# Sums of probabilities in cross-attention: contiguous adds on two engines in place of strided reductions

### Which function is being tuned?

```python
x = x + _L0_xattn_ref(_layernorm(x), ctx_1024, ctx_1024, WQ, WK, WV, WO, bO)   # the change is here
x = x + _L0_attn_ref(_layernorm(x), ...)
x = x + _L0_ffn_ref(_layernorm(x), ...)

def _L0_xattn_ref(Q, K, V, WQ, WK, WV, WO, bO):
    q = (Q @ WQ).reshape(N, ql, HEADS, DK)          # N 8, ql 64, HEADS 16, DK 64
    k = (K @ WK).reshape(N, kl, HEADS, DK)          # kl 1601
    v = (V @ WV).reshape(N, kl, HEADS, DV)
    compat = jnp.einsum('nqhk,nlhk->nhql', q, k) / math.sqrt(DK)
    weights = jax.nn.softmax(compat, axis=3)
    attn = jnp.einsum('nhqk,nkhv->nqhv', weights, v).reshape(N, ql, HEADS * DV)
    return attn @ WO + bO
```

### Which lines change?

The two reductions of a group on VectorE become adds of whole pairs of key tiles, 128x512 each: `add_first` adds pairs 0+1, then 2, then 3 into `sum_a`. GpSimd adds pairs 4+5 into `sum_b` and the last tile onto it (`add_last`), behind the group's low parts. `add_all` on VectorE adds `sum_a` and `sum_b`, then the two halves into `psum_c`, which has one buffer in place of two; it stands behind the shifts of the next group. The third add of a group stands in front of the next group's maxima. The first shift of a group waits for GpSimd's adds. Apart from that, ScalarE evicts the first context transposes of a group before the last two exponential units of the group before, not after them. Three small buffers move to share the space of `mb`.

```diff
-    sum2 = sb("sum2", [P, 2, QW])
-    psum_c = sb("psum_c", [P, 2, QW])
+    sum_a = sb("sum_a", [P, 2, QW])
+    sum_b = sb("sum_b", [P, 2, QW])
+    psum_c = sb("psum_c", [P, QW])
...
-            def add_up(g):
-
-                pool.wait_ge(part_sums, 2 * g + 2)
-                pool.tensor_tensor(sum2[0:JR, 1, :], sum2[0:JR, 1, :], pf[0:JR, JF, :], ALU.add).then_inc(sum_all, 1)
-                pool.wait_ge(sum_all, g + 1)
-                pool.tensor_tensor(psum_c[:, g % 2, :], sum2[:, 0, :], sum2[:, 1, :], ALU.add).then_inc(sum_ready, 1)
+            def add_last(g):
+
+                if g:
+                    pool.wait_ge(sum_ab, g)
+                pool.tensor_tensor(sum_b[:], pair(pf, 4), pair(pf, 5), ALU.add).then_inc(sum_b_step, 1)
+                pool.wait_ge(sum_b_step, 2 * g + 1)
+                pool.tensor_tensor(sum_b[0:JR, 0, :], sum_b[0:JR, 0, :], pf[0:JR, JF, :], ALU.add).then_inc(sum_b_step, 1)
...
             def group(g):
                 if g >= 2:
                     ot_copy(g - 2)
+                units = ct_units(g)
+                for b, n in units[:1]:
+                    ct_split_hi(b, n)
                 if g:
                     exps(g - 1, 5)
                     exps(g - 1, 6)
-                for b, n in ct_units(g):
+                for b, n in units[1:]:
                     ct_split_hi(b, n)
...
-            def part_sum(g, h):
-
-                dve.wait_ge(exp_done, NBK * g + 3 * h + 3)
-                dve.tensor_reduce(sum2[:, h, :], pf[:, 6 * h:6 * h + 6, :].rearrange("p j n -> p n j"), AX.X, ALU.add
-                                  ).then_inc(part_sums, 1)
+            def add_first(g, i):
+
+                dve.wait_ge(exp_done, NBK * g + i + 1)
+                if i > 1:
+                    dve.wait_ge(sum_a_step, 3 * g + i - 1)
+                elif g:
+                    dve.wait_ge(sum_ready, g)
+                dve.tensor_tensor(sum_a[:], pair(pf, 0) if i == 1 else sum_a[:], pair(pf, i), ALU.add
+                                  ).then_inc(sum_a_step, 1)
+
+            def add_all(g):
+                dve.wait_ge(sum_a_step, 3 * g + 3)
+                dve.wait_ge(sum_b_step, 2 * g + 2)
+                dve.tensor_tensor(sum_a[:], sum_a[:], sum_b[:], ALU.add).then_inc(sum_ab, 1)
+                dve.wait_ge(sum_ab, g + 1)
+                dve.tensor_tensor(psum_c[:], sum_a[:, 0, :], sum_a[:, 1, :], ALU.add).then_inc(sum_ready, 1)
 
             def shift(g, i):
 
                 if i == 0:
                     dve.wait_ge(mb_ready, g + 1)
                     if g:
-                        dve.wait_ge(sum_ready, g)
+                        dve.wait_ge(sum_b_step, 2 * g)
...
             def group(g):
                 if g:
                     units = ct_units(g)
+                    add_first(g - 1, 3)
                     maxima(g, 0)
                     if g >= 2:
                         heads(g - 2)
                     if units:
                         ct_split_lo(*units[0])
                     maxima(g, 1)
-                    part_sum(g - 1, 1)
                     if units:
                         ct_split_lo(*units[1])
                     maxima(g, 2)
...
                 for i in range(5, NBK):
                     shift(g, i)
-                part_sum(g, 0)
+                if g:
+                    add_all(g - 1)
+                add_first(g, 1)
+                add_first(g, 2)
```

More of the change, by code:

```diff
@@ L70, in perceiver_layer @@
     warm = sb("warm", [P, 8])
-    colmax = sb("colmax", [P, 2, 2 * NT])
-    colsum = sb("colsum", [P, 2, 2 * NT])
-    colinv = sb("colinv", [P, 2, 2 * NT])
     m2 = sb("m2", [P, 2, QW])
     mq = sb("mq", [P, 2])
+    mb_at = place[0]
     mb = sb("mb", [P, QW])
+    colmax, colsum, colinv = (sb(name, [P, 2, 2 * NT], at=mb_at + n * 16 * NT)
+                              for n, name in enumerate(("colmax", "colsum", "colinv")))
     rb = sb("rb", [P, P])
     oT = sb("oT", [P, KD, QW])
-    sum2 = sb("sum2", [P, 2, QW])
-    psum_c = sb("psum_c", [P, 2, QW])
+    sum_a = sb("sum_a", [P, 2, QW])
+    sum_b = sb("sum_b", [P, 2, QW])
+    psum_c = sb("psum_c", [P, QW])
     base = place[0]
@@ L189, in perceiver_layer @@
             sem("s_filled"), sem("run_max"), sem("mx_filled"), sem("mq_ready"), sem("bc_filled"), sem("mb_ready"))
-        shifted, exp_done, lo_done, part_sums, sum_all, sum_ready = (
-            sem("shifted"), sem("exp_done"), sem("lo_done"), sem("part_sums"), sem("sum_all"), sem("sum_ready"))
+        shifted, exp_done, lo_done, sum_a_step, sum_b_step, sum_ab, sum_ready = (
+            sem("shifted"), sem("exp_done"), sem("lo_done"), sem("sum_a_step"), sem("sum_b_step"), sem("sum_ab"),
+            sem("sum_ready"))
         av_half, av_done, ot_copied, sm_filled, rb_ready, wv_filled, heads_done = (
@@ L444, in _ @@
                     split_lo(b, 1)
-                add_up(g)
+                add_last(g)
                 if g == NG - 4:
@@ L854, in add_y @@
                 dve.tensor_tensor(xs[:, i, :], ps[:, Y_BANK[n][i], 0:D], xs[:, i, :], ALU.add).then_inc(x_ready, 1)
-            part_sum(NG - 1, 1)
+            add_first(NG - 1, 3)
             dve.wait_ge(xb_ready, NI)
@@ L861, in _ @@
             ln_last(1, 0)
+            add_all(NG - 1)
             add_y(0, 1)
@@ L1064, in sums @@
                     ins = pe.matmul(ps[lo:lo + DH, SMB, 0:P].rearrange("p (t q) -> p t q", t=2), ones[:],
-                                    psum_c[:, g % 2, :].rearrange("p (t e q) -> p t e q", t=2, e=2)[:, :, e, :],
+                                    psum_c[:].rearrange("p (t e q) -> p t e q", t=2, e=2)[:, :, e, :],
                                     start=True, stop=True)
```

### What does the profiler show before the change?

One profiled execution on the slowest core, in us unless ns is written; L12 is line 12 of the kernel. 1 busy time (PEld: TensorE's weight loads), 2 busy tenths in 40 slices (PEclk: granted clock), 3 DMA queues, 4 the chain that ended last, 5 costly groups with the idle time before them and its releaser, 6 DMA issues.

```text
span 916.5 us, 17623 instructions
## 1 busy us (share of the span) xinstructions
PE 836.2 (91%) x7322; PEld 808.3 (88%) x7322; DVE 701.8 (77%) x992; ACT 380.5 (42%) x774; POOL 424.7 (46%) x360
## 2 busy tenths in 40 slices
PE   7999988999899989998999989999998989999878
PEld 6899988998899889988998989898998989988778
DVE  5887777777778677778777687878777887688885
ACT  4544443443333343344444433444444324265542
POOL 4344456444643484448444664465445967250000
PEclk9999999999999999999999999999999999999999
DMA  8100001000200010001000020002100004040000
GB/s 261 73 2 1 1 1 72 2 1 2 72 1 1 2 62 11 1 2 45 30 1 1 1 72 1 1 2 73 46 30 1 1 1 138 17 134 1 2 1 24
DMA packets 14767, 27.36 MB, mean 30 GB/s; under 512 B 2776, under 2 KB 12768, under 8 KB 13664
## 3 DMA queue, kind: packets, MB, share of 16 engines
q1 hardware_dynamic: 14400, 25.97, 8.4%
q10 hardware_dynamic: 288, 0.26, 0.1%
HBM read 25.71 MB, written 0.52 MB: 29 GB/s over the span
## 4 chain that ended last, share of the span: by engine, by line
PE 54%; DVE 27%; ACT 10%; issue 9%; DMA 0%; SPq 0%; DVEq 0%; ACTq 0%
PE ps L1091 23%; PE ps L1042 17%; PE ps L988 6%; DVE sum L760 6%; ACT pr L522 4%; DVE m L740 4%; ACT pf L523 3%; DVE rb L775 2%; DVE ctxA L729 2%; DVE m L750 2%; PE ps L1034 2%; DVE heads L906 1%; DVE ctxB L729 1%; ACT ctxs L531 1%; DVE m L744 1%
## 5 line engine op out<-in xcount | busy, mean ns | idle before, releaser
L412 POOL TENSOR_TENSOR pr<-pf,pr 128x512 fp32r<-128x512 f32 (+1 forms) x224 | 264.7, 1223 | 224.1 <-ACT pf L523 224.1
L1091 PE MATMUL ps<-pr,ctxs 128*128 128x256 f32 (+1 forms) x2496 | 326.6, 288 | 0.3 <-DVE q L719 0.3
L1091 PEld LDWEIGHTS ps<-pr,ctxs 128*128 128x128 f32 (+1 forms) x2496 | 310.7, 194 | 2.3 <-DVE q L719 0.6
L760 DVE TENSOR_REDUCE sum<-pf 128x256 f32<-128x1536 f32 x64 | 189.9, 2968 | 30.8 <-ACT pf L523 30.8
L1042 PE MATMUL ps<-qp,ctxA 128*128 128x256 f32 x1536 | 209.1, 287 | 0.0
L1042 PEld LDWEIGHTS ps<-qp,ctxA 128*128 128x128 f32 x1536 | 191.0, 190 | 2.2
L770 DVE TENSOR_TENSOR pf<-ps,mb 128x512 f32<-128x512 f32 (+1 forms) x224 | 129.5, 644 | 56.3 <-ACT mb L514 56.3
L522 ACT ACTIVATE pr<-pf 128x512 fp32r<-128x512 f32 (+1 forms) x224 | 132.6, 592 | 70.2 <-PE ps L1091 69.5
L1042 PE MATMUL ps<-qp,ctxB 128*128 128x256 f32 (+1 forms) x960 | 124.1, 287 | 31.7 <-DVE ctxA L729 18.1
L514 ACT ACTIVATE mb<-ps 128x256 f32<-128x256 f32 x32 | 12.3, 385 | 335.8 <-PE ps L1057 335.8
L1042 PEld LDWEIGHTS ps<-qp,ctxB 128*128 128x128 f32 (+1 forms) x960 | 116.9, 182 | 36.0 <-DVE ctxA L729 21.0
(11 more groups left out here) (107 smaller groups left out, 845.1 us busy)
## 6 DMA issues: line engine op xcount, KB each, us to landing
raw<-in_ctx_dram SPq DMA_DIRECT2D x8, 1536.0 KB
WKs<-in_L_xattn_WK_dram SPq DMA_DIRECT2D x4, 256.0 KB, 7.3
WQs<-in_L_xattn_WQ_dram SPq DMA_DIRECT2D x4, 256.0 KB, 7.5
WVs<-in_L_xattn_WV_dram SPq DMA_DIRECT2D x1, 1024.0 KB, 11.3
WOs<-in_L_xattn_WO_dram SPq DMA_DIRECT2D x1, 1024.0 KB, 5.5
nat<-in_L_attn_q_w_dram SPq DMA_DIRECT2D x1, 1024.0 KB, 5.9
nat<-in_L_attn_k_w_dram SPq DMA_DIRECT2D x1, 1024.0 KB, 9.8
nat<-in_L_attn_v_w_dram SPq DMA_DIRECT2D x1, 1024.0 KB, 11.9
```

What stands on the lines that cost most here:

```text
L412: pool.tensor_tensor(pair(pr[:, 1, :, :], i), pair(pf, i), pair(pr[:, 0, :, :], i).bitcast(F32), ALU.subtract).then_inc(lo_done, 1)
L760: dve.tensor_reduce(sum2[:, h, :], pf[:, 6 * h:6 * h + 6, :].rearrange("p j n -> p n j"), AX.X, ALU.add).then_inc(part_sums, 1)
L1091: ins = pe.matmul(ps[:, OB, k * QW:(k + 1) * QW], ctxs[0:r, j, c, k * P:(k + 1) * P], pr[0:r, a, j, :], start=(j == 0 and a + c == 0), sto ...
```

### How long did it take before?

| | |
|---|---|
| median of 3 runs | 918.82 us (912.8 to 924.75) |
| profiled execution, its own time | 918.28 us |
| its span | 916.5 us |
| TensorE matmul (PE) busy | 836.2 us, 91% |
| VectorE (DVE) busy | 701.8 us, 77% |
| ScalarE (ACT) busy | 380.5 us, 42% |
| GpSimd (POOL) busy | 424.7 us, 46% |
| `part_sum`, L760, 64 reductions | 189.9 us busy, 2968 ns each |
| `low_part`, L412, 224 subtractions | 264.7 us busy |

### What was predicted before the run?

The kernel was taken as bound by a loop through its engines, closing over VectorE's maxima. Waits of 31 x 3 = 93 us, less perhaps 10 us from the evictions, made about 1000 us, range 895 to 1050.

### Did it help?

Run time went up by 11.4%.

The changed kernel takes 1023.1 us (median of 4 runs, 1021.43 to 1023.63) against 916.91 us for the kernel before on the same chip. The ratio is 1.1144, with a 95% interval from 1.1065 to 1.1223: 11% slower. The profiled execution has a span of 1021.8 us, against 916.5 us before.

The account below looks back on a forecast made before the run.

Parts of the forecast that it names:

- the mechanism: VectorE's adds with both inputs in SBUF stand beside GpSimd's subtractions: 3.15 us in place of 0.42 us.
- three subtractions: In the kernel before, the 3.15 us operation was said to end only after three back-to-back GpSimd subtractions had gone by.
- in every group: VectorE stands from 444.0 until GpSimd's six low parts end at 450.4; TensorE waits some 3 us per group, 31 x 3 = 93 us.
- turns at about 1 us each: Milder case: VectorE gets turns between low parts but pays about 1 us for each; time near 920 us, no separate chance.
- the forecast 7: In the group read, VectorE's maxima start 7 us later than 447.3, after the stand and the adds.
- the saved work: Reductions of 3.05 and 2.88 us leave VectorE, adds of about 3.1 us come: 2.8 us less work per group.
- 31.6 us of TensorE's waits for the evictions: TensorE waits 18.1 + 13.5 us for the context evictions; the change was to relieve these waits.
- about 885 us without contention: Time expected from less VectorE work and earlier evictions alone, before counting adds that stand beside GpSimd.
- The earlier ScalarE eviction: ScalarE's earlier context eviction was to help with TensorE's eviction waits of 18.1 + 13.5 us; no separate size given.

### Why was the prediction right, and where it was right by luck?

**The main cause.** The change replaces VectorE operations with one SBUF input (reductions) by operations with two (adds) and puts them beside GpSimd's subtractions, which read SBUF as well. Such an add waits while a GpSimd instruction reads SBUF. The changed kernel took 1023.1 us against 916.9; with reductions in the very places of the adds, the same order and split of the tiles and nearly the same waits, it took 899.9 us. With GpSimd's low parts turned into constants, which read nothing, it took 855.0 us (the kernel before took 911.4 us on the chip of these two runs), and its 128x512 adds fell from about 1.5 us to 0.69. The Trainium skill, page "SBUF — State Buffer", section "Who interferes with whom", states that a VectorE instruction with two SBUF inputs contends with a GpSimd instruction that reads SBUF, not with one that only writes it. By that rule the constants free VectorE and the reductions never wait; the measured 0.69 us and psum_c's reduction of 2.0 to 2.08 us in all 32 groups agree.

**The direction and the size of the time.** The prediction said slower, about 1000 us, within 895 to 1050, with 65% for slower. 1023.1 us lies in the range. It read the mechanism from the kernel before, where one maximum with two SBUF inputs took 0.42 us alone and 3.15 us beside GpSimd. That reading was right in kind. The GpSimd instructions that passed in that row were the rest of a 128-row subtraction, its 65-row piece and a 65-row addition, not three subtractions.

**How the loss is spread.** The prediction had VectorE stand through GpSimd's whole run in every group, with 3 us lost in each of 31 groups, 93 us. The step that failed is this "in every group". The kernel before had shown it already. The 3.15 us were the longest of seven such stands in the cross-attention, the others took 2.0 to 2.2 us, and in three of the seven the maximum (L750) was let in behind the first subtraction. In one of the three it ended 0.3 us after GpSimd's second piece, of 65 rows, had begun at 338.07 us:

```profile
334.62 4.10 POOL L407 TENSOR_TENSOR ctxs<-raw,ctxs 128x1536 fp32r<-128x1536 f32 x2
336.35 2.06 DVE L750 TENSOR_TENSOR m<-m 128x256 f32<-128x256 f32 x1
```

In the changed kernel, in 24 of the 31 intervals between groups (from one group's copy of its maximum to the next), VectorE was let in behind each low part. Adds took 1.3 to 1.6 us there, and the intervals grew by 1.5 us each, 35.8 us together. In the seven intervals behind a batch's first group the 128x256 add stood 12.4 us, and those grew by 9.9 us each, 69.1 us together. Half the loss in most groups and three times the loss in seven gave nearly the forecast sum; that is partly luck.

**What turn-taking costs.** The prediction said that with turns at about 1 us each the time would stay near 920 us. That was too low. Turns cost 0.6 to 0.9 us for each 128x512 add, yet the 24 intervals with turns alone lost 36 us. With the long stands of the 128x256 add gone, by one more wait of GpSimd at each batch start, the kernel still took 982.2 us against 916.7. Five operations in a row stand in front of the next maxima, so in the group read these began 7.65 us after the shifts in place of 3.3, 4.3 us later and not the forecast 7. The reciprocal behind them released the second context transposes late, and TensorE waited 54.8 us there.

**What the saved work is worth.** The prediction counted 31.6 us of TensorE's waits for the evictions and came to about 885 us without contention. Measured against the kernel before with the same constants, the change is worth 905.3 - 855.0 = 50 us. In that undisturbed kernel the maxima also came in time (they cost TensorE 3.5 us of waits in the other), and TensorE was busy 820.0 us in place of 830.3. So the saved work was put too low, at 32 us, and what the contention took, about 155 us against these two kernels without it (an estimate from the ratios 1.1144, 0.9377 and 0.9929), is larger than the net loss shows. The earlier ScalarE eviction, which the prediction also named as a help, gave nothing alone: 917.5 us against 916.7, with TensorE's eviction waits still at 18.1 and 13.6 us. The second eviction's low part stood behind the reduction on VectorE.

**Lost clock.** The kernel before had a mean granted clock of 0.987, the changed one 0.936. After the change TensorE idled some 10 us at each batch start, and the granted clock fell to its lower level (1.2 GHz) for part of the time around it. The forecast had no term for this. TensorE's busy time rose by 858.3 - 836.2 = 22 us for the same 7322 matmuls. Windows of the changed kernel around one such wait (length, busy us of each engine with counts, then the mean granted clock), and in a group without it:

```profile
468.00:478.00 10.00, 0.00 (x0) 0.00 (x0) 10.00 (x1) 2.67 (x7) 10.00 (x9) 0.70 0.00 0
478.00:484.50 6.50, 6.05 (x50) 5.96 (x51) 6.05 (x9) 0.00 (x0) 2.48 (x3) 0.68 0.72 254
508.00:512.00 4.00, 4.00 (x36) 4.00 (x35) 3.08 (x6) 0.60 (x1) 0.46 (x1) 1.00 0.00 0
```

TensorE did nothing for 10 us (0.00, x0), and in the 6.5 us after it worked at a mean clock of 0.68. From 472 to 482 us the granted clock was 0.50, the lower level: it fell while TensorE stood, and TensorE's first 3.55 us of work ran at it. No experiment isolates this part; it is read from the trace only.

**What stays open.** Why VectorE is let in between GpSimd's instructions in one place and not in another is not settled. A self-wait of GpSimd in the seven groups brought the time from 1023.1 to 982.2 us and the 12.4 us add to 0.57 us, so the long stand needs GpSimd instructions that follow the context split without a gap. The 65-row piece that ends the split is a suspect, but its size was not varied, and it is not enough by itself. In the kernel with reductions one maximum with two SBUF inputs met the same context split at seven batch starts. In five it was let in 0.3 us into the GpSimd addition that followed the 65-row piece at once (2.3 or 3.3 us in all), and in two it stood through that addition (4.5 us).

### What carries over to other kernels?

Before moving a sum from a reduction to adds on VectorE, count the SBUF inputs and look at what GpSimd reads in the same stretch: with both inputs in SBUF, an add of 0.69 us took 1.3 to 1.6 us beside GpSimd, and one of 0.42 us took 12.4 us in the worst place. A trace of the old kernel can show this already: here in a VectorE maximum that took 0.42 us at least and 3.15 us at most. Read all such places and not the longest alone. Here the better move was the split of the sum between the engines with reductions kept on VectorE, 899.9 us against 911.4 (1.3%). VectorE was busier in it than before (713.4 us against 701.8). TensorE's 31.6 us of waits for the evictions were gone, as no 2.9 us operation stands between the maxima any more, and 19.1 us of waits for the reciprocal stood in their place; what an engine does ahead of the waited-for work counts, not its sum.

### What did the runs show of the hardware that was not expected?

- A VectorE add of 0.42 us stood 12.4 us while nine GpSimd instructions passed, and one GpSimd wait giving a gap of about 0.1 us before the low parts reduced it to 0.57 us. In the groups around it, equal back-to-back low parts let VectorE in one by one.
- GpSimd pays too: six low parts that took 7.02 us took 8.96 us with adds between them, and 7.11 us beside reductions.
- A VectorE reduction over 1024 elements per partition with the summed axis strided by a whole tile (256 sums of four) took 2.04 us; in the self-attention of the same kernel one over 1024 contiguous elements (16 sums of 64) took 1.21 us. Whether the stride or the number of sums makes the difference was not tried.
